# A decoder layer's attention: value products of two head pairs in one batch, with six buffers for the transposed probabilities

## What was changed

The value products of a group's two pairs are made in one batch of sixteen matmuls, in the slot where the second pair's were made before; the slot of the first pair has none any more. The transposed probabilities of four heads now wait at the same time, so `pT` has six buffers instead of two, and ScalarE's copy into a buffer waits for the value products of the pair six heads earlier. The waits for `v_ready` and `oT_ready` stand ahead of the one batch. The number and shapes of all instructions are otherwise the same.

```diff
+PT_BUFS = 6
...
 def meets_values(s):
 
     if s % SLOTS == AT["last values"][0]:
         return head_in(s - 3)
-    if s % 2 or s % SLOTS == AT["last values"][0] + 1:
+    if s % SLOTS == AT["last values"][0] + 1:
         return None
-    return head_in(s - 4)
+    pair = head_in(s - 4)
+    return pair if pair and pair[1] % HG == 2 else None
...
-        pT = sb("pT", [P, 2, NT, T])
+        pT = sb("pT", [P, PT_BUFS, NT, T])
...
+        def turned_place(b, h):
+
+            return (b * NH + h) % PT_BUFS
...
                 pe.wait_ge(pT_ready.sem, pT_ready.at(b, off, h + 2))
-                if hl == 0:
-                    pe.wait_ge(v_ready.sem, v_ready.at(b, off, g + 1))
-                    pe.wait_ge(oT_ready.sem, oT_ready.at(b, off, g))
-                for k in range(NT):
-                    for i in range(2):
-                        slot = (hs + i) % 2
-                        last = nc.tensor.matmul(oT_ps[i * HD:(i + 1) * HD, (hl // 2) * T:(hl // 2 + 1) * T],
-                                                v_sb[:, g % 2, k, (hl + i) * HD:(hl + i + 1) * HD],
-                                                pT[:, slot, k, :], start=k == 0, stop=k == NT - 1,
-                                                skip_group_check=True)
-                last.then_inc(pv_done.sem, 1)
+                pe.wait_ge(v_ready.sem, v_ready.at(b, off, g + 1))
+                pe.wait_ge(oT_ready.sem, oT_ready.at(b, off, g))
+                for h2 in (h - 2, h):
+                    hl = h2 % HG
+                    for k in range(NT):
+                        for i in range(2):
+                            last = nc.tensor.matmul(oT_ps[i * HD:(i + 1) * HD, (hl // 2) * T:(hl // 2 + 1) * T],
+                                                    v_sb[:, g % 2, k, (hl + i) * HD:(hl + i + 1) * HD],
+                                                    pT[:, turned_place(b + off, h2 + i), k, :], start=k == 0,
+                                                    stop=k == NT - 1, skip_group_check=True)
+                    last.then_inc(pv_done.sem, 1)
...
-                back = next(head_in(s - 2 - i) for i in (2, 4, 6, 8) if head_in(s - 2 - i))
-
-                act.wait_ge(pv_done.sem, pv_done.at(b, back[0], back[1] // 2 + 1))
+
+                act.wait_ge(pv_done.sem, pv_done.at(b, off, (h - PT_BUFS) // 2 + 1))
                 act.wait_ge(probs_turned.sem, probs_turned.at(b, off, h + 1))
-                nc.scalar.activation(flat(pT[:, s % 2, :, :]), pT_ps[s % 2][:], ACT.Copy).then_inc(pT_ready.sem, 1)
+                nc.scalar.activation(flat(pT[:, turned_place(b + off, h), :, :]), pT_ps[s % 2][:],
+                                     ACT.Copy).then_inc(pT_ready.sem, 1)
```

## What the kernel has to compute

```python
def _L0_attn_ref(x, Wq, Wk, Wv, Wo):
    ...
    attn = jax.nn.softmax(jnp.einsum('bhqd,bhkd->bhqk', q, k) * scale, axis=-1)
    out = jnp.einsum('bhqk,bhkd->bhqd', attn, v)
    out = out.transpose(0, 2, 1, 3).reshape(B, T, H * hd)
    return out @ Wo
...
x = x + _L0_attn_ref(_layernorm(x, axis=-1), L0_attn_Wq, ...)
x = x + _L0_xattn_ref(_layernorm(x, axis=-1), ctx_1024, mask_BxS_ik0, L0_xattn_Wq, ...)
x = x + _L0_ffn_ref(_layernorm(x, axis=-1), L0_ffn_Wg, L0_ffn_We, L0_ffn_be)
```

## Where the time went without the edit

| what | value |
|---|---|
| median of 3 runs | 519.73 us (519.73 to 520.19) |
| the profiled execution's own time | 518.99 us |
| its span on the slowest core | 517.0 us (all cores 514.1 to 517.0) |
| mean granted TensorE clock of the cores, share of full | 0.969 to 0.979 |
| PE (matmul) busy | 466.0 us, 90% |
| PEld (weight load) busy | 379.2 us, 73% |
| DVE (VectorE) busy | 301.6 us, 58% |
| ACT (ScalarE) busy | 278.4 us, 54% |
| POOL (GpSimd) busy | 193.8 us, 37% |
| chain that ended last | PE 68%, DVE 9%, issue 8%, ACT 6%, POOL 4% |

### Its profile

How to read it: one execution, slowest core, us unless ns; L and a number is a source line. 1 busy time by engine, 2 the same in 40 slices (tenths; PEclk the granted TensorE clock), 3 DMA queues, 4 the chain that set the end, 5 groups by cost and what they waited for, 6 DMA issues and landing times.

```text
span 517.0 us, 9831 instructions; the slowest of 8 cores (514.1 to 517.0 us)
## 1 busy us (share of the span) xinstructions
PE 464.6 (90%) x3422; PEld 376.6 (73%) x3422; DVE 301.4 (58%) x961; ACT 278.8 (54%) x812; POOL 193.8 (37%) x189
## 2 busy tenths in 40 slices
PE   4649787789999899999999899999999999999777
PEld 4637555678778678888788778788787877887565
DVE  3767644465778464554767464564768364543347
ACT  3226776388564664276555663376565562476610
POOL 1136433154565532053465441143555441134300
PEclk9759989899999999999999999999999999999999
DMA  7941413000000000010000000010000000000000
GB/s 181 281 130 42 122 41 93 1 22 22 1 2 2 1 1 11 6 42 22 1 1 2 1 1 11 15 33 22 0 2 2 12 1 0 27 1 1 1 7 20
DMA packets 13328, 15.32 MB, mean 30 GB/s; under 512 B 2016, under 2 KB 10208, under 8 KB 13280
## 3 DMA queue, kind: packets, MB, share of 16 engines
q1 hardware_dynamic: 12864, 14.69, 10.2%
q10 hardware_dynamic: 416, 0.01, 0.0%
HBM read 13.65 MB, written 1.05 MB: 28 GB/s over the span
## 4 chain that ended last, share of the span: by engine, by line
PE 67%; DVE 9%; issue 8%; ACT 7%; POOL 4%; POOLq 0%; ACTq 0%; DVEq 0%
PE unit_ps L620 14%; PE score_ps L778 11%; PE oT_ps L812 10%; PE pT_ps L794 9%; PE unit_ps L608 7%; PE wo_ps L838 7%; PE unit_ps L630 5%; ACT probs L962 3%; POOL probs L1388 2%; ACT pT L950 1%; POOL k_sb L1370 1%; DVE probs L1113 1%; DVE swap L1130 1%; PE pT_ps L630 1%; DVE oT_lo L1268 1%
## 5 line engine op out<-in xcount | busy, mean ns | idle before, releaser
L1388 POOL TENSOR_TENSOR probs<-probs,inv_sum 128x512 f32<-128x512 f32 x128 | 132.9, 1040 | 215.4 <-DVE inv_sum L1096 215.4
L962 ACT ACTIVATE probs<-score_ps,neg_max 128x256 f32<-128x256 f32 x128 | 59.6, 477 | 45.8 <-DVE neg_max L1103 45.8
L950 ACT ACTIVATE pT<-pT_ps 128x512 f32<-128x512 f32 x128 | 75.5, 593 | 15.8 <-PE pT_ps L794 15.7
L794 PE MATMUL pT_ps<-ident,probs 128*128 128x128 f32 x512 | 78.9, 281 | 4.3 <-POOL probs L1388 3.7
L962 ACT ACTIVATE probs<-probs,neg_max 128x256 f32<-128x256 f32 x128 | 63.6, 500 | 31.1 <-DVE probs L1113 31.1
L778 PE MATMUL score_ps<-k_sb,q_sb 64*128 64x256 f32 x512 | 73.4, 405 | 7.1 <-ACT probs L962 3.9
L794 PEld LDWEIGHTS pT_ps<-ident,probs 128*128 128x128 f32 x512 | 56.2, 141 | 31.3 <-issue 28.7
L812 PE MATMUL oT_ps<-pT,v_sb 128*64 128x256 f32 x512 | 70.3, 396 | 4.5 <-ACT pT L950 4.4
L1113 DVE TENSOR_SCALAR_CACHE_REDUCE probs<-score_ps,mask_add 128x256 f32<-128x256 f32 x128 | 54.2, 479 | 14.7 <-PE score_ps L778 14.3
L620 PE MATMUL unit_ps<-xs_hi,w_lo 128*128 128x256 f32 x176 | 53.9, 306 | 8.9 <-issue 8.9
L778 PEld LDWEIGHTS score_ps<-k_sb,q_sb 64*128 64x128 f32 x512 | 44.8, 186 | 20.1 <-issue 6.6
(11 more groups left out here) (190 smaller groups left out, 1022.7 us busy)
## 6 DMA issues: line engine op xcount, KB each, us to landing
landing<-dram_we SPq DMA_DIRECT2D x8, 256.0 KB, 3.0
landing<-dram_ckv SPq DMA_DIRECT2D x7, 256.0 KB, 12.5
landing<-dram_so SPq DMA_DIRECT2D x4, 256.0 KB, 10.7
landing<-dram_cq SPq DMA_DIRECT2D x4, 256.0 KB, 10.9
landing<-dram_co SPq DMA_DIRECT2D x4, 256.0 KB, 3.7
xn<-dram_ctx SPq DMA_DIRECT2D x4, 256.0 KB, 2.7
landing<-dram_sv SPq DMA_DIRECT2D x3, 256.0 KB, 8.7
x_in<-dram_x SPq DMA_DIRECT2D x3, 256.0 KB, 2.7
```

The costliest lines, as they stand in the source:

```text
L794: last = nc.tensor.transpose(pT_ps[s % 2][:, k * T + t * P:k * T + (t + 1) * P], probs[:, hs % P_BUFS, t, k * P:(k + 1) * P], ident[:])
L950: nc.scalar.activation(flat(pT[:, s % 2, :, :]), pT_ps[s % 2][:], ACT.Copy).then_inc(pT_ready.sem, 1)
L962: last = nc.scalar.activation(dst, src, ACT.Exp, bias=neg_max[:, h % STATS, t:t + 1], scale=1.0 if h < H else -1.0, accum_out=row_sum[:, h ...
L1388: nc.gpsimd.tensor_tensor(weights, weights, inv.unsqueeze(2).to_broadcast([P, NT, T]), ALU.mult).then_inc(probs_ready.sem, 1)
```

## Timing with the edit

The edit cost 1.2% of the run time.

| | kernel before | changed kernel |
|---|---|---|
| median | 519.73 us (519.48 to 520.19) | 525.84 us (524.62 to 526.76) |
| ratio to before | 1 | 1.0118, 95% interval 1.0099 to 1.0136 |
| spans of the eight cores in the profiled execution | 514.1 to 517.0 us | 518.8 to 522.7 us |

The account below looks back on a forecast made before the run. TensorE was taken to bound the kernel: 519.7 - 7.4 (merged batches) - 2 (oT_lo waits) + 2 (probability waits) + 1 (gap filler) = 513.3 us, stated as 513. Range 507 to 518.5 us.

Parts of the forecast that it names:

- TensorE bounds the kernel, so the time that merging saves arrives in full on its path: Whole kernel: TensorE's matmul queue is busy 90% and holds 68% of the wait chain, so 7.4 us saved counts directly.
- longer waits for probabilities: TensorE's waits for probabilities, 5.3 us before, should grow by about 2 us because oT_hi and exponentials move later on ScalarE.
- A merged group saves 0.23 us: Value products: eight more matmuls in one batch cost 0.80 us, a separate batch 1.03 us; 32 merged batches save 7.4 us.
- The spacing of 0.10 us per matmul: Within a value batch: one matmul about every 0.10 us, so eight more in the same batch cost 0.80 us.
- The projection waits less for `oT_lo`: Output projection: of its 10.5 us of waits for oT_lo, about 2 us should vanish.
- The gap between the attentions loses filler, 1 us together: Mid-sequence head gap: first pair's products move behind a unit, losing up to 1 us per sequence, say 1 us together.
- The strongest way to the other side: Delayed exponentials stall all 32 groups by 0.4 us and four gaps lose 1 us each: 529 us; slower had chance 0.14.

## Review

### Why the prediction was wrong

The forecast was 513 us, 6.7 us faster; measured were 525.8 us, 6.1 us slower. **The main cause: in a core's first sequence TensorE waits for other engines, so moving products from one slot to another moves them out of waits. The filled slots paid for them, the emptied ones gave little back, and behind the lengthened waits TensorE's clock was at half for twice as long as before. From slot 4 on the first sequence took 5.8 us more (110.25 instead of 104.44).** With only the first sequence put back into the old order, the kernel took 519.5 us against 519.3 us of the kernel before on the same chip (ratio 1.000, 0.9987 to 1.0012), and the other three sequences, still merged, ran as in the changed kernel. (Sequences of a core are counted from 1; a stretch is measured from the start of one slot's scores to that of another's, as the median of the cores.)

Point by point:

- *TensorE bounds the kernel, so the time that merging saves arrives in full on its path.* This step failed. 90% busy and 68% of the chain are averages over the span. The page of the kernel before has TensorE busy for 7 tenths in four slices of 12.9 us in a row, from 52 to 103 us (the fifth to the eighth digit), against 8 or 9 tenths from there to the last three slices, and from slot 4 to slot 20 of the first sequence, 42.7 to 99.2 us, four of its waits were for probabilities and exponentials (in total, times, longest):

```profile
PE   5649777799899899999999999999998999999787
```

```profile
PE pT_ps L794 <- POOL probs L1388: 4.1, 2, 2.6
PE score_ps L778 <- ACT probs L962: 2.7, 2, 1.9
```

  Emptying slot 12 there turned 1.01 us of products into a new wait of 1.09 us for probabilities, and the stretch from its scores to the next stayed at 5.31 us; emptied slots 4 and 8 gave back 0.45 and, where the clock stayed up, 0.24 us, where 1.01 us had been spent on the products of each. The filled slots 6 and 10 grew by 0.66 and 0.87 us. The forecast had longer waits for probabilities, but as an even 2 us over the whole kernel. In the first sequence alone the order of work cost about 0.8 us or more up to slot 20 (57.37 us, worked out in the next point, against 56.57), and the second attention lost 1.4 us at the full clock (49.26 against 47.86).
- *The clock.* It was not in the sum at all. Behind the longer waits the granted clock fell to 0.5 for 3.4 us at a time; from slot 4 to slot 20 of the first sequence the median core spent 6.8 us so, where it spent 3.4 us before. One such stretch lay over a batch of sixteen products, which then took 3.46 instead of 1.95 us. With matmuls of no use put into four of these waits, the clock did not fall there, and on the four cores on which it did not fall anywhere up to slot 20 these slots took 58.28 us instead of 60.99 us, with 0.91 us of added cost inside: 57.37 us without it. The low clock thus cost the changed kernel about 3.6 us. That is the upper bound of its share in the 4.4 us by which these slots grew, as the kernel before had one low stretch too; counting that one at half its length, an estimate, the share is at least 1.9 us. The Trainium skill, "Advanced Engine Details and Errata", section "Clock Domains", says that the array's clock is gated to 1.2 GHz when idle; the granted clock of 0.5 behind waits agrees.
- *A merged group saves 0.23 us.* The sign is right, the size was not: sixteen products in one batch take 0.86 us more than eight, not 0.80, and a batch of its own costs 1.01 us, not 1.03, so 0.15 us is saved. The spacing of 0.10 us per matmul had been read from a batch's modelled end. Over 32 groups that is 4.8 instead of 7.4 us. In the gap between the attentions merging saved nothing (25.75 us with the pairs apart, 25.74 us merged); why stays open.
- *What of it arrived in sequences 2 to 4.* TensorE is idle for only 2.7 us of 114 us in the second and third sequence, in either kernel, but 1.5 us were won in 333 us, against 24 x 0.15 = 3.6 us, and this with 1.3 us less of waiting for `oT_lo` in each of these two. Part of the rest is a new wait. With slot 32 emptied, slot 34 comes 1 us earlier, and its sixteen products wait 0.75 us in each of the two for transposes that ScalarE has not yet copied, so that this slot takes 1.68 us more (7.65 instead of 5.97) and not 0.86. In the second sequence:

```profile
259.98 1.95 PE L818 MATMUL oT_ps<-pT,v_sb 128*64 128x256 f32 x16 [0.75 <-ACT pT L955]
```

  The emptied slots 8 and 12 gave back 0.45 and 0.71 us there; why not 1.01 stays open. In the last sequence, which has no next one's projections to fill its second attention, slots 20 to 34 won nothing (35.6 us in both), where the second and third sequence won 2.2 us (39.96 to 37.78).
- *The closing stretch.* It had no term. From the scores of the last sequence's slot 34 to the end the changed kernel took 36.8 instead of 35.6 us on the cores on which the clock held, and 38.5 instead of 36.9 us where it fell once: 1.2 us or more that take back most of what the three later sequences won.
- *The projection waits less for `oT_lo`.* Right in kind and near in size: 10.5 us became 7.2 us, forecast were 2 us of gain. It is inside the stretches above.
- *The gap between the attentions loses filler, 1 us together.* The gap itself is neutral in the later sequences, as these times of slots 14 to 20 show. In the first sequence keeping them apart shortened the median from 27.89 to 26.77 us, but where the clock held it makes no difference there either: 25.12 us with the pairs apart, 25.06 us with them merged and the useless matmuls in the waits.
- *The strongest way to the other side* was said to be stalls in all 32 groups, 529 us. The side was right, but the place was not: the first sequence with its clock, and the end of the last one, were enough.

The stretches give 5.8 - 1.5 + 1.2 = 5.5 us of the 6.1 us. The rest was not pinned down. The first scores start up to 3 us apart on the cores of one run, in either kernel, and came 1.1 us later in the changed kernel's profile (median over the cores), but with the six buffers alone they came 1.6 us later and nothing was lost, so this is not put down to the change. How the time that the order costs splits between GpSimd's and ScalarE's queues stays open too: putting the exponentials ahead of the copy `oT_hi` on ScalarE moved them 1.6 us forward and left the filled slot 10 at 6.83 us, so that order is not it.

### What to carry to other kernels

Before work is moved from one slot to another, read the wait that follows it in the slot that it leaves: if the engine waits there anyway, nothing comes back, and the slot that takes the work still pays. Do this by stage, as one odd stage (here the first sequence, with the weights to split) can outweigh the steady state: 5.8 us lost in one sequence, 1.5 us won in three, 1.2 us lost again at the end. Where waits grow, look at the granted clock in small windows as well as at idle time, and compare cores on which it fell equally often: a median over all of them hid the loss at the end.

### What the hardware showed that was not expected

- In the changed kernel waits of 1.6 to 2.1 us of TensorE, with shorter ones close by, were followed by 3.4 us at 1.2 GHz. Where such a stretch fell varied between cores of one run: slots 8 to 10 of the first sequence took 6.01 us on the cores on which none fell there and up to 7.54 us on the others.
- The same length of low clock cost different amounts by its place. In the changed kernel with matmuls of no use in its waits, one stretch of 3.4 us shortly before slot 20 cost 1.2 us (59.5 against 58.28 us for slots 4 to 20). At 74 to 81 us, in the kernel with six buffers and the old order, 6.8 us of low clock took no longer than 3.4 us (56.55 and 56.56 us for slots 4 to 20): that TensorE waits there anyway is the likely reason, but it was not tested.
- Merging eight and eight matmuls of 128x64 by 256 in fp32, between batches of another tile shape, saved 0.15 us (1.01 + 1.01 us became 1.87 us). Between other neighbours, an output projection and a projection's unit ahead of the two batches, merging saved nothing (25.75 and 25.74 us for slots 14 to 20).
